# A state-space layer and a gated MLP on one core: the step passes through PSUM, GpSimd keeps the last columns, and work moves by one state

### Which function is being tuned?

```python
def reference(x, ctx, in_proj_w, conv_w, conv_b, x_proj_w, dt_proj_w, dt_proj_b, A_log, D, w_gate, w_up, w_down):
    # x [4, 512, 512], ctx [4, 512, 256]; 512 channels, 16 states, 4 taps, rank 16, hidden 2048; all float32
    z = layernorm(x)                                     # z is used as [batch, channel, position]
    xin = einsum("ed,bld->bel", in_proj_w, ctx)
    u = silu(causal_conv(xin, conv_w) + conv_b)          # 4 taps for each channel
    dt_lo, Bm, Cm = split(einsum("ke,bel->bkl", x_proj_w, u), [16, 32])
    delta = softplus(einsum("er,brl->bel", dt_proj_w, dt_lo) + dt_proj_b)
    A = -exp(A_log)
    for t in range(512):                                 # a scan over positions, for each channel and state
        state = state * exp(delta[t] * A) + (delta[t] * u[t]) * Bm[t]
        y[t] = sum_n(state * Cm[t])
    x = x + ((y + D * u) * silu(z)).swapaxes(1, 2)
    h = layernorm(x)
    return x + (silu(h @ w_gate.T) * (h @ w_up.T)) @ w_down.T
```

### What was edited?

The step (delta) times u is no longer made by DVE from two operands in SBUF: ScalarE copies half of delta into the PSUM tile, and DVE multiplies that tile by u in place. The last columns of the states are kept by GpSimd, ahead of its own scaling, and no longer by ScalarE. Softplus' logarithm is an operation of its own, one slot behind the exponential, and GpSimd adds delta in slot 15, where it did so in slot 14. Of the gate and up tiles two (the 13th and the 16th) come one slot later, and one of the down tiles of the second set. The input projections come in slots 3 and 5 (before: 4 and 6), what ScalarE does with them in 4 and 6 (5 and 7), and the convolutions in 4 and 6 (5 and 7). The statistics and the shift of z's norm on DVE, and its reciprocal root on GpSimd, come one slot earlier as well. The other positions have become named constants with the values that they had.

```diff
-TILE_SLOT = (8, 9, 10, 10, 11, 12, 12, 13, 14, 14, 15, 16, 16, 17, 18, 18)
-DOWN_SLOT = ((10, 11, 12, 12, 13, 14, 14, 15, 16, 16, 17, 18, 18, 19, 20, 20),
-             (21, 21, 21, 21, 21, 22, 22, 22, 22, 22, 22, 23, 23, 23, 23, 23))
+TILE_SLOTS = ((8, 9, 10, 10, 11, 12, 12, 13, 14, 14, 15, 16, 17, 17, 18, 19),
...
+DOWN_SLOTS = (((10, 11, 12, 12, 13, 14, 14, 15, 16, 16, 17, 18, 18, 19, 20, 20),
...
+              ((21, 21, 21, 21, 21, 22, 22, 22, 22, 22, 23, 23, 23, 23, 23, 23),
...
+YTURN_SLOT = [2, 3]
+IN_SLOT = [3, 5]
+NTURN_SLOT = [6, 6]
+XPROJ_SLOT = 9
+DT_SLOT = [11, 12]
+TAKE_IN_SLOT = [4, 6]
+NORM_Y_SLOT = [5, 5]
+TAKE_NORM_SLOT = [7, 7]
+TANH_U_SLOT = 8
+NORM_Z_SLOT = 9
+TANH_Z_SLOT = 9
+HALF_Z_SLOT = 9
+ROWS_SLOT = 10
+ACC_SLOT = 10
+SOFT_SLOT = [12, 13]
+SOFT_EXP_SLOT = 13
+SOFT_LN_SLOT = 14
+STEP_SLOT = 15
+RSTD_Y_SLOT = 3
+RSTD_Z_SLOT = 3
+SILU_Z_SLOT = 9
+ADD_Y_SLOT = [2, 3]
+STATS_Y_SLOT = 3
+SHIFT_Y_SLOT = 4
+CONV_SLOT = [[4, 4, 4], [6, 6, 6]]
+STATS_Z_SLOT = 3
+TAKE_LOW_SLOT = [7, 7]
+SHIFT_Z_SLOT = 5
+SILU_U_SLOT = 8
+FINISH_SLOT = [4, 8]
...
-        def due(slots, u, n, inside):
-
-            now = [(u - 1, k) for k, s in enumerate(slots) if s == n and (inside or 0 <= u - 1 < UNITS)]
-            return now + [(u - 2, k) for k, s in enumerate(slots) if s == n + NST and (inside or 0 <= u - 2 < UNITS)]
+        def due(slots, u, n, inside, lag=0):
+
+            found = []
+            for back in (1, 2):
+                if inside or 0 <= u - back < UNITS:
+                    own = slots[2] if not inside and u - back == UNITS - 1 else slots[1] if not inside and (
+                        u - back == UNITS - 2) else slots[0]
+                    found += [(u - back, k) for k, s in enumerate(own) if s + lag == n + NST * (back - 1)]
+            return found
 
...
                 nc.scalar.activation(tmp[:], gate[:], ACT.Tanh, scale=0.5).then_inc(zth_ready, 1)
+
+            def half_z(u):
+
                 act.wait_ge(zth_ready, 2 * u + 1)
                 nc.scalar.activation(tmp[:], tmp[:], ACT.Copy, scale=0.5, bias=0.5).then_inc(zth_ready, 1)
...
-            def soften_more(u):
+            def soften_exp(u):
 
                 act.wait_ge(dt_read, 2 * (u + 1))
                 nc.scalar.activation(tmp[:], tmp[:], ACT.Exp, scale=-1.0).then_inc(soft_step, 1)
+
+            def soften_ln(u):
+
                 act.wait_ge(soft_step, 2 * u + 1)
                 nc.scalar.activation(tmp[:], tmp[:], ACT.Ln, bias=1.0).then_inc(soft_step, 1)
...
+            def copy_step(u, h):
+
+                wait(act, input_ready, NST * u)
+                act.wait_ge(delta_ready, u + 1)
+                nc.scalar.activation(ps_du[:], delta[h][:], ACT.Copy, scale=0.5).then_inc(step_copied, 1)
 
...
-            def save(u, b, n):
-
-                act.wait_ge(scanned, 2 * (NST * u + n + 1))
-                nc.scalar.activation(carry[:, :, n:n + 1], st[n % SBUFS][:, :, L - 1:L], ACT.Copy).then_inc(saved, 1)
-
...
             soften(0, 0, 1)
-            soften_more(0)
+            soften_exp(0)
+            soften_ln(0)
+            copy_step(0, 0)
             decays(0, 0, 0)
...
-                    for v, tile in due(tuple(s + 1 for s in TILE_SLOT), u, n, inside):
+                    for v, tile in due(TILE_SLOTS, u, n, inside, 1):
                         tanh_gate(v, tile, inside or v < UNITS - 1 or tile < HT - LOWS)
-                    if prepares and n in (5, 7):
-                        take_in(u + 1, 1 - h, (n - 5) // 2)
-                    if turns and n == 5:
-                        norm_y(u - 1, 1 - h)
-                    if turns and n == 7:
-                        take_norm(u - 1, 0)
-                        take_norm(u - 1, 1)
-                    if prepares and n == 8:
...
+                    if prepares and n == ACC_SLOT:
                         start_acc(u + 1, 1 - h)
-                    if prepares and n in (12, 13):
-                        soften(u + 1, 1 - h, n - 12)
-                    if prepares and n == 13:
-                        soften_more(u + 1)
+                    for i in range(2):
+                        if prepares and n == SOFT_SLOT[i]:
+                            soften(u + 1, 1 - h, i)
+                    if prepares and n == SOFT_EXP_SLOT:
+                        soften_exp(u + 1)
+                    if prepares and n == SOFT_LN_SLOT:
+                        soften_ln(u + 1)
                     if not inside and u == 0 and n < 12 and n % 2 == 0:
                         split_high(10 + n // 2)
                     if scans and n < NST - 1:
                         decays(u, h, n + 1)
                     elif prepares and n == NST - 1:
+                        copy_step(u + 1, 1 - h)
                         decays(u + 1, 1 - h, 0)
-                    if scans and h == 0:
-                        save(u, b, n)
             schedule(act, unit)
 
 
...
                 pool.wait_ge(scanned, 2 * (NST * u + n + 1))
+                s = st[n % SBUFS]
                 if h == 0:
-
+                    nc.gpsimd.tensor_tensor(carry[:, :, n:n + 1], s[:, :, L - 1:L], ones[:], ALU.mult).then_inc(saved, 1)
                     pool.wait_ge(saved, NST * b + n + 1)
-                s = st[n % SBUFS]
                 nc.gpsimd.tensor_tensor(s[:], s[:], crow[n // 2 % 2][:, n % 2:n % 2 + 1, :].broadcast_to([P, ET, L]),
                                         ALU.mult).then_inc(scaled, 1)
 
...
                 for n in range(NST):
-                    if prepares and n == 14:
+                    if prepares and n == STEP_SLOT:
                         step_u(u + 1, 1 - h)
                     if scans:
                         scale(u, h, b, n)
...
             def times_u(u, h):
 
-                dve.wait_ge(delta_ready, u + 1)
-                nc.vector.scalar_tensor_tensor(ps_du[:], delta[h][:], 0.5, u2[:], ALU.mult, ALU.mult).then_inc(du_ready, 1)
+                dve.wait_ge(step_copied, u + 1)
+                nc.vector.tensor_tensor(ps_du[:], ps_du[:], u2[:], ALU.mult).then_inc(du_ready, 1)
 
...
                 scans, prepares, turns, downs = stages(u, inside)
                 for n in range(NST):
...
                     if not inside and u == 0 and n < 12 and n % 2 == 1:
                         split_low(DVE_LATE_SPLITS[n // 2])
-                    if turns and n in (2, 3):
-                        add_y(u - 1, 1 - h, b if h else b - 1, n - 2)
-                    if turns and n == 3:
+                    for t in range(TT):
+                        if turns and n == ADD_Y_SLOT[t]:
+                            add_y(u - 1, 1 - h, b if h else b - 1, t)
+                    if turns and n == STATS_Y_SLOT:
                         stats_y(u - 1, 1 - h)
-                    if turns and n == 4:
+                    if turns and n == SHIFT_Y_SLOT:
                         shift_y(u - 1)
-                    if prepares and n in (5, 7):
-                        convolve(u + 1, (n - 5) // 2)
-                    if scans and h == 0 and (inside or u > 0) and n == 4:
+                    for i in range(2):
+                        if prepares and n in CONV_SLOT[i]:
+                            convolve(u + 1, i, [tap for tap in range(TAPS - 1) if CONV_SLOT[i][tap] == n])
+                    if scans and h == 0 and (inside or u > 0) and n == STATS_Z_SLOT:
                         stats_z(b)
-                    if turns and n == 7:
-                        take_low(u - 1, 0)
-                        take_low(u - 1, 1)
-                    if downs and n == 4:
-                        finish(u - 2, h, 0)
-                    if scans and h == 0 and (inside or u > 0) and n == 6:
+                    for t in range(TT):
+                        if turns and n == TAKE_LOW_SLOT[t]:
+                            take_low(u - 1, t)
+                    if scans and h == 0 and (inside or u > 0) and n == SHIFT_Z_SLOT:
                         shift_z(b)
-                    if prepares and n == 8:
+                    if prepares and n == SILU_U_SLOT:
                         silu_u(u + 1)
-                    if downs and n == 8:
-                        finish(u - 2, h, 1)
+                    for t in range(TT):
+                        if downs and n == FINISH_SLOT[t]:
+                            finish(u - 2, h, t)
                     if prepares and n == 15:
```

More of the change, by code:

```diff
@@ L34 @@
 DVE_SPLITS, DVE_LATE_SPLITS = (6, 7, 8, 9), (10, 11, 12, 13, 14, 15)
-TILE_SLOT = (8, 9, 10, 10, 11, 12, 12, 13, 14, 14, 15, 16, 16, 17, 18, 18)
-DOWN_SLOT = ((10, 11, 12, 12, 13, 14, 14, 15, 16, 16, 17, 18, 18, 19, 20, 20),
-             (21, 21, 21, 21, 21, 22, 22, 22, 22, 22, 22, 23, 23, 23, 23, 23))
+TILE_SLOTS = ((8, 9, 10, 10, 11, 12, 12, 13, 14, 14, 15, 16, 17, 17, 18, 19),
+              (8, 9, 10, 10, 11, 12, 12, 13, 14, 14, 15, 16, 17, 17, 18, 19),
+              (8, 9, 10, 10, 11, 12, 12, 13, 14, 14, 15, 16, 17, 17, 18, 19))
```

(88 more changed lines are left out.)

### What does the profiler show before the change?

How to read it: one execution, slowest core, us unless ns; L and a number is a source line. 1 busy time by engine, 2 the same in 40 slices (tenths; PEclk the granted TensorE clock), 3 DMA queues, 4 the chain that set the end, 5 groups by cost and what they waited for, 6 DMA issues and landing times.

```text
span 951.0 us, 12539 instructions
## 1 busy us (share of the span) xinstructions
PE 723.0 (76%) x3968; PEld 549.1 (58%) x3968; DVE 715.0 (75%) x1027; ACT 452.2 (48%) x1012; POOL 630.5 (66%) x374
## 2 busy tenths in 40 slices
PE   2402202698799888899799779888899868999997
PEld 2201102587557664778367655777377727876883
DVE  4599879978797779967996989877996797831220
ACT  5556824764456535663376335653576244301100
POOL 4477899777777668778676977777776868730000
PEclk8555555799889999999899999999999979999999
DMA  8686575596547753595459554775378545941420
GB/s 330 207 292 189 174 251 145 132 274 192 142 91 228 231 167 89 164 300 184 101 135 273 177 144 114 223 254 167 89 198 232 161 129 154 266 136 50 150 90 22
DMA packets 59796, 167.50 MB, mean 176 GB/s; under 512 B 6976, under 2 KB 7360, under 8 KB 59728
## 3 DMA queue, kind: packets, MB, share of 16 engines
q1 hardware_dynamic: 33808, 72.28, 22.7%
q10 hardware_dynamic: 17856, 65.02, 19.6%
q0 software_dynamic: 8064, 29.36, 17.2%
HBM read 124.43 MB, written 12.85 MB: 144 GB/s over the span
## 4 chain that ended last, share of the span: by engine, by line
PE 41%; DVE 27%; issue 13%; ACT 11%; POOL 3%; DMA 3%; SPq 1%; ACTq 1%; DVEq 1%; POOLq 0%
PE ps L463 26%; PE ps L443 11%; DVE st L913 6%; DVE st L894 5%; DVE st L908 4%; ACT ps_da L604 3%; DVE ps_du L879 2%; ACT gate L535 2%; DVE ps L859 2%; DVE gu L963 1%; PE ps L410 1%; DMA low_parts<-gu 1%; DMA brow<-bc_rows 1%; POOL st L747 1%; PE ps L388 1%
## 5 line engine op out<-in xcount | busy, mean ns | idle before, releaser
L747 POOL TENSOR_TENSOR st<-st,crow 128x1024 f32<-128x1024 f32 x128 | 317.2, 2515 | 163.0 <-ACT carry L611 88.2
L463 PE MATMUL ps<-xhigh,whigh 128*128 128x256 f32 x1024 | 322.4, 315 | 48.7 <-DVE gu L963 37.7
L604 ACT ACTIVATE ps_da<-delta,decay 128x255 f32<-128x255 f32 (+1 forms) x512 | 221.2, 468 | 251.4 <-DVE st L913 130.8
L463 PE MATMUL ps<-xhigh,wlow 128*128 128x256 f32 x1024 | 294.2, 287 | 0.0
L463 PE MATMUL ps<-xlow,whigh 128*128 128x256 f32 x1024 | 293.7, 287 | 0.0
L443 PE MATMUL ps<-wd,gu 128*128 128x512 f32 x512 | 249.5, 620 | 24.7 <-DVE x L969 23.0
L463 PEld LDWEIGHTS ps<-xhigh,whigh 128*128 128x128 f32 x1024 | 198.5, 194 | 77.9 <-issue 40.7
L463 PEld LDWEIGHTS ps<-xlow,whigh 128*128 128x128 f32 x1024 | 199.5, 195 | 14.2 <-issue 14.1
L463 PEld LDWEIGHTS ps<-xhigh,wlow 128*128 128x128 f32 x1024 | 198.6, 194 | 0.0
L913 DVE TENSOR_TENSOR_SCAN st<-ps_da,carry,st 128x256 f32<-128x256 f32 x256 | 174.9, 732 | 2.7 <-DVE st L894 2.2
L443 PEld LDWEIGHTS ps<-wd,gu 128*128 128x128 f32 x512 | 94.9, 200 | 118.6 <-issue 99.1
(11 more groups left out here) (73 smaller groups left out, 546.8 us busy)
## 6 DMA issues: line engine op xcount, KB each, us to landing
wlow<-low_parts ACTq DMA_DIRECT2D x124, 512.0 KB, 4.2
acc<-st POOLq DMA_DIRECT2D x56, 512.0 KB, 6.0
brow<-bc_rows SPq DMA_DIRECT2D x64, 256.0 KB, 4.3
crow<-bc_rows SPq DMA_DIRECT2D x64, 256.0 KB, 3.4
gu<-in_w_gu SPq DMA_DIRECT2D x10, 512.0 KB, 5.8
low_parts<-gu SPq DMA_DIRECT2D x10, 512.0 KB, 5.1
xch<-in_x SPq DMA_DIRECT2D x4, 1024.0 KB, 8.0
wd<-in_w_down SPq DMA_DIRECT2D x8, 512.0 KB, 5.8
```

The source lines that it names most:

```text
L463: mm = nc.tensor.matmul(bank[:, i * L:(i + 1) * L], weights, data[:, k, :], start=(k == 0 and m == 0), stop=(k == DT - 1 and m == 2))
L604: a = nc.scalar.activation(ps_da[i][:, e, 1 - h:], delta[h][:, et, 1 - h:], ACT.Exp, scale=decay[:, et, n:n + 1])
L747: nc.gpsimd.tensor_tensor(s[:], s[:], crow[n // 2 % 2][:, n % 2:n % 2 + 1, :].broadcast_to([P, ET, L]), ALU.mult).then_inc(scaled, 1)
```

### How long did it take before?

| What | Value |
|---|---|
| Median of 3 runs | 952.22 us |
| Profiled execution, time and span | 952.83 us, span 951.0 us |
| PE busy | 723.0 us (76%) |
| DVE busy | 715.0 us (75%) |
| POOL busy | 630.5 us (66%) |
| ACT busy | 452.2 us (48%) |
| One unit of the steady stretch, 535 to 636 us | PE 86.74, DVE 85.13, POOL 75.64, ACT 53.29 us busy of 101 us |
| The last 113 us | PE 106.35, DVE 23.76, ACT 10.28, POOL 3.54 us busy |
| Granted clock of TensorE in those two stretches | 0.97 and 0.99 |

### What happened to the run time?

The edit saved 4.9% of the run time.

The kernel now takes 906.88 us (903.22 to 908.29, 4 runs), beside 952.73 us of the kernel before on the same chip: 45.85 us less, a ratio of 0.951 (0.9475 to 0.9545). The forecast was 927 us with a range of 908 to 946, so the direction held and the time came out just under the range.

A forecast was written before the change was run, and what follows sets the result against it. In steady 101 us units PE is busy about 87 us, DVE about 85; neither alone sets the pace, the engines wait for each other. Sum: 952 - 17 (product) - 8 (split and spread tiles) = 927 us, range 908 to 946.

The forecast's parts named there:

- The product costs 3 us less, the copy takes 1.2 us of it: End of a unit: product from 4.52 to 1.2 us, ScalarE's new copy 1.2 us; 2.1 us saved per unit, 17 in eight.
- runs beside GpSimd's scaling: End of a unit: DVE's 4.52 us product starts once GpSimd's delta is there and runs beside GpSimd's scaling; no separate size.
- PE's next tile starts only behind the product: End of a unit: the next state and PE's next tile start only behind DVE's product, PE after 3.90 us of idling.
- The split and the spread tiles: Middle of a unit: splitting exponential from logarithm and spreading tiles give back say 1 us per unit, 8 us in eight.
- GpSimd's waiting for the columns: Middle of a unit: GpSimd waited 47.9 us in four units for ScalarE's column copies, said to lie behind its softplus block.
- GpSimd's own columns pay for adding delta later: Middle of a unit: GpSimd's own copies free it by up to 24 us per first half, paying for delta one state later.
- A late delta: Strongest way to the other side: late delta makes DVE wait 2.5 us more per unit; with other losses 963 us; slower 0.11.

### Why was the prediction right in direction and too small?

A slot is here the time from one of DVE's 16 products of step and row of B in a unit to the next, counted from 0; units 3 to 7 of the eight are the steady ones, and odd units are first halves of a batch.

**The main cause.** Most of the gain is that of the order of the work and of the engine that does it, and little of it needs the cheaper product. With the product made from SBUF as before and everything else changed, the kernel took 911.72 us beside 954.59: the moves alone give 42.9 of the 45.9 us. The product alone, added to the kernel before, gives 11.4 us, but much of that is the same time. Undone one at a time in the changed kernel (906.88 us), the split of softplus is worth 14.0 us, the columns on GpSimd 10.0 us, the two later tiles 9.5 us, the product through PSUM 4.4 us, and the earlier projections and convolutions cost 9.5 us.

**The product costs 3 us less, the copy takes 1.2 us of it: 2.1 us per unit, 17 us.** Right in direction, too large in size. The product went from 4.5 to 1.23 us, and added alone to the kernel before it gave 11.4 us. At the jump to the loop's head almost nothing is gained (slot 15 of that unit 11.2 us before, 10.5 with the product alone), and the first of the eight products had taken only 1.23 us before. The copy takes 1.03 us and, with the product alone, made DVE wait 1.75 and 1.30 us at the ends of two steady units; in the changed kernel it is off DVE's path at the ends of all steady ones. Inside the changed kernel the product is worth only 4.4 us (about the noise of such a difference, but slot 15 of second halves grows by a clear 2.1 us with the product put back), as the new order alone already keeps the two engines apart in the first halves.

**Why the product was slow.** The prediction read that it "runs beside GpSimd's scaling" and did not say what follows. In the kernel before, the one product with GpSimd idle took 1.23 us, and another, at the end of a first half, 5.66 us (5.66 to 5.75 at all four of these ends, 3.32 or 3.33 at the three ends of second halves):

```profile
43.68 1.23 DVE L879 SCALAR_TENSOR_TENSOR ps_du<-delta,u 128x1024 f32<-128x1024 f32 x1 [7.49 <-POOL delta L779]
...
128.34 5.66 DVE L879 SCALAR_TENSOR_TENSOR ps_du<-delta,u 128x1024 f32<-128x1024 f32 x1 [3.40 <-POOL delta L779]
...
127.95 4.95 POOL L747 TENSOR_TENSOR st<-st,crow 128x1024 f32<-128x1024 f32 x2
132.97 3.21 POOL L754 TENSOR_TENSOR st<-st 128x1024 f32<-128x1024 f32 x1
```

GpSimd's two scalings end at 132.90 us and the product at 134.00, 1.10 us behind, about the time of its own work; GpSimd's addition, started at 132.97, takes 3.21 in place of 2.4 us. Each engine stands still while the other reads. The Trainium skill says this in "SBUF — State Buffer", section "Who interferes with whom": a VectorE instruction with two inputs in SBUF contends with a GpSimd instruction that reads SBUF, one with at most one input there, outside the two-port modes, does not, and issue order decides who blocks. By that rule, the trace agrees: 1.22 to 1.23 us for all eight products through PSUM, and with the product put back, 3.31 us where GpSimd was first and 1.23 or 1.24 us at the other five.

**PE's next tile starts only behind the product, after 3.90 us of idling.** This step fell. The wait is marked "issue", stands at one end of a unit out of eight, the one where the loop's jump is, and is still there after the change (PE 1.30, ScalarE 2.69, DVE 2.94 us). With the product through PSUM alone in the kernel before, PE stands nearly as long, though the product takes 1.23 us:

```profile
532.27 0.41 PE L464 MATMUL ps<-xhigh,whigh 128*128 128x256 f32 x1 [3.80 <-issue]
```

So the product was not its cause; the wait did not enter the sum.

**The split and the spread tiles give back a tenth to a third of DVE's 10.7 us of waiting for the tanh, 8 us in eight units.** This is the step that failed. The places were right, the term was far too small: a tenth to a third of 10.7 us is 8.6 to 28.5 us in eight units, the sum took the low end of it, and the runs show 14.0 + 9.5 = 23.5 us. Slot 14 shrank from 9.9 to about 7 us in every steady unit; with the logarithm alone put back it is as long as before in these units, and the kernel takes 14.0 us more (921.53 us). The tiles gave another 9.5 us (916.18 us with them put back). The price could have been read from the timeline of the kernel before:

```profile
515.34 1.06 ACT L576 ACTIVATE tmp<-tmp 128x1024 f32<-128x1024 f32 x1
516.42 1.28 ACT L578 ACT_TABLE_LOAD   x1
517.71 1.06 ACT L578 ACTIVATE tmp<-tmp 128x1024 f32<-128x1024 f32 x1
518.79 1.28 ACT L604 ACT_TABLE_LOAD   x1
...
522.19 0.42 DVE L957 SCALAR_TENSOR_TENSOR gu<-gu,ps 128x256 f32<-128x256 f32 x1 [5.64 <-ACT gu L629]
```

ScalarE's block of exponential, logarithm and two loads of tables, 1.06 + 1.28 + 1.06 + 1.28 = 4.7 us, had DVE idle for 5.64 us, about half of its waiting for the tanh in this unit, and cutting it in two leaves 2.65 to 2.82 us of waiting in slot 14 and puts 1.21 to 1.54 us into slot 15. The other half of that waiting lies in other slots, and so do two thirds of GpSimd's waiting for the columns (8.0 of 24.3 us in this unit lie behind the block), which the prediction had put behind the block as a whole.

**GpSimd's own columns pay for adding delta later, with nothing in the sum.** A second term that was too small: it measured 10.0 us. With the columns back on ScalarE the kernel took 916.86 us: delta comes late, the product waits 1.99 us for the copy, and slot 15 of a first half takes 9.7 in place of 7.6 us. A late delta does cost time, then, and the columns on GpSimd keep it from being late. That its later slot alone would have cost this is not shown.

**Not foreseen: the earlier projections lose.** With them and z's statistics where they had been, the kernel took 896.97 us, the fastest of all: 9.5 us that the change loses. Slot 3 of steady first halves takes 6.5 us in place of 9.3, and ScalarE's wait for these projections falls from 14.5 to 3.3 us, but which of the moved operations costs the time was not tried. That this loss and the too large term for the product brought the time nearer to the forecast is luck.

**What doesn't add up by itself.** The single undoings sum to 14.0 + 10.0 + 9.5 + 4.4 - 9.5 = 28.4 us, 17.5 us short of 45.9. Part of it is shown: in steady first halves either the product through PSUM or the new order alone empties slot 15 (11.0 us before in the seventh unit, 7.6 with either, 7.6 with both), so undoing one shows nothing there, though together they give 3.8 us in the third and 3.4 us in the seventh unit, some 7 us. The place of delta's addition (slot 15 in place of 14) was not undone by itself; the rest of the shortfall, about 10 us, stays open. Each of the five differences is good to 4 or 5 us only, so it may be noise.

### What carries over to other kernels?

Where several engines are each busy 75 to 90% of a stretch, cut it at a repeated instruction and compare the pieces: the long ones show where an in-order engine stands behind a block of another, and splitting or moving that block can give as much as making an operation cheaper, or more (14.0 us for moving one logarithm; a product made more than three times faster gave 11.4 us alone and 4.4 us on top of the moves). Judge moves one by one, since a bundle that wins can hold one that loses: here 9.5 us. Before pricing a DVE operation that reads two operands from SBUF, look at what GpSimd runs beside it, and put one operand into PSUM, or let DVE go first, which makes GpSimd's operation the one that waits (3.29 us in place of 2.4 here).

### What did the runs show of the hardware?

- DVE, waiting for GpSimd, did not get in between two GpSimd instructions that stood back to back: a product started 0.39 us behind the first of two scalings (4.95 us together) waited for both, 5.66 us in all. The three other products at such ends did the same (5.68 to 5.75 us).
- In this kernel ScalarE loads a table ahead of each logarithm and again ahead of the exponentials behind it, 1.28 us each time. The loads were as many with the logarithm in the next slot (17 in all); only their place changed.
- At the one jump back to the loop's head PE, ScalarE and DVE stood for 1.3 to 4.3 us with nothing else to wait for that the profile shows (before: PE 3.90, ScalarE 4.28; after: PE 1.30, ScalarE 2.69, DVE 2.94 us). Behind a long product DVE's share of it was hidden (0.26 us of idling before, 2.94 us after), which took back part of the gain in that unit: 102.5 to 97.5 us, where its neighbour of the same kind went from 102.4 to 94.6.
